# Splitting the early expert weights sooner, moving lambda's last step, and leaving out five filler matmuls at the end of attention 0

## The chip, the cores and the metric

The kernel runs on the 8 cores of one Trainium2 chip, one sequence of 256 tokens on each core, without any exchange between cores. The metric is the device time in microseconds (us) of the slowest core. The time before is the median of three runs.

## What is computed

Two transformer layers on x of shape 256 x 256 for each core, each with a conditioned norm (shift, scale and gate come from a product of a condition vector with `wmod`). Layer 0 is a 16-head attention with rotary positions and a mixture of 16 experts of width 176, of which 6 are taken for each token. Layer 1 is a "differential" attention and a feed-forward of width 1024. Cut to what the change touches:

```python
# layer 0, end of the attention
y = softmax(q @ k.T / 4) @ v
x = x + gate0a * (y @ wo.T)                     # kernel: (gate0a * wo) is formed once
# layer 0, experts (22 tiles of 128 hidden columns; layer 1's feed-forward: 8 more)
y = sum_e cw[:, e] * ((silu(h @ w_gate[e].T) * (h @ w_up[e].T)) @ w_down[e].T)
# layer 1, attention
lam = exp(sum(lambda_q1 * lambda_k1)) - exp(sum(lambda_q2 * lambda_k2)) + LAMBDA_INIT
out = (softmax(s1) - lam * softmax(s2)) @ v
```

## The kernel before

Each engine has its own list of instructions, written out by hand, and waits on semaphores where it needs another's work. The order inside one engine's list is therefore fixed.

**Weights.** The 30 tiles of weights (22 for the experts, 8 for the feed-forward) come by DMA into 4 raw slots (`weights_load`, on SyncE). Each raw tile t is split into a high part (`weights_hi`, L759 on ScalarE or L761 on GpSimd) and a low part (`weights_lo`, L767, always GpSimd). The load of tile t waits until the low part of tile t-4 is done, since it reuses its slot. The first six tiles (`EARLY_SPLITS`) are split on GpSimd alone, the others have ScalarE's high part. GpSimd splits tiles 0 to 2, then turns the table `which` into floats (L1752), then waits for `gate0a` and multiplies the output weights of attention 0 by it (`gate_weights`, L495, four blocks, one for each group of heads), and only then splits tiles 3 to 5. It next works for the experts, whose tile 6 waits for ScalarE.

**End of attention 0.** TensorE works through 16 heads, in four groups. `values(g)` (L595) weighs the values of group g, which needs the exponentials of its four heads (ScalarE, L670). VectorE then copies the sums (`copy_sums`, L707), ScalarE takes logarithm and exponential of the negative (L674, L679), VectorE scales (`scale_out`, L714), and `project(g)` (L608) multiplies by the gated output weights and adds up in `y`. `project(3)` ends the sum, in two row tiles, and VectorE adds each to x (L474). Then come the norm (bn_stats L236, bn_aggr L240, logarithm and exponential L254 and L257, normalised rows L245), its transposes on TensorE (L265), h (L272, L279), the router and the experts.

`keep_clock` (L107) issues filler matmuls on a bf16 tile of zeros, which nothing reads. Three of them stand between `project(0)` and `values(3)`, two between `project(2)` and `project(3)`.

**Between layer 0 and layer 1's attention.** After the norm of layer 1, TensorE makes queries, keys and values (L308, three products for each of two row tiles, then the values), VectorE finishes the gate (`gate_vector`, L200, L203, L206), then lambda (`neg_lam`, L1815, one number for each partition, from the two numbers of `lam_exp`), then rotates queries and keys in `qkv_vector_rotate` (products L343 to L345 from PSUM and the table, sums L349) for row tile 0 and row tile 1. The first product on row tile 0 needs TensorE's second product (`qk_done` 1), the products on row tile 1 need its sixth (`qk_done` 4). ScalarE writes the stacks (L390, L392), copies values (L362) and transposed rows (L445); GpSimd writes the low parts (L404, L407); TensorE transposes (L434). In this stretch GpSimd also makes the low part of tile 26 (L767).

**Layer 1's attention.** 24 chunks. VectorE takes the maxima of chunk r (`max_of(r)`, L1333 and L1335) twelve chunks ahead of the chunk m that the others work on. `neg_lam` is first used in `scale_set(1)` (L1347), in the step m = 10 of this loop.

Of the kernel before, what the change touches and what calls it, by code (L numbers as in the profile page):

```python
# [103 lines left out]
def keep_clock(pe, c, bank, count):  # L104

    for _ in range(count):
        pe.matmul(c.ps[:, bank, :], c.warm[:, 0:P], c.warm[:, :], start=True, stop=True)  # L107
# [383 lines left out]
def gate_weights(g, c, o, f, mo):  # L491

    if f == 0:
        g.wait_ge(mo.sems.gate_ready, mo.i + 1)
    g.tensor_tensor(c.wo[:, f, :], c.wo[:, f, :], mo.gate[:], ALU.mult).then_inc(o.wo_gated, 1)  # L495
# [23 lines left out]
def key0_bank(h):  # L519
    return 1 - h % 2 if h < LATE0 else (4, 5, 0, 1)[(h - LATE0) % 4]  # L520
# [20 lines left out]
def attention0_tensor(pe, c, q, o, mo, next_mo):  # L541
# [59 lines left out]
    def project(g):  # L601
        pe.wait_ge(o.scaled, g + 1)
        pe.wait_ge(o.wo_gated, g + 1)
        if g == 0:

            pe.wait_ge(o.max_placed, 2 * GROUPS)
        for t in range(BT):
            mm = pe.matmul(ps[:, y0_bank(t), 0:D], c.o[:, g, t * P:(t + 1) * P], c.wo[:, g, :],  # L608
                           start=(g == 0), stop=(g == GROUPS - 1), skip_group_check=True)
            if g == GROUPS - 1:  # L610
                mm.then_inc(o.y_done, 1)
# [16 lines left out]
    for h in range(HEADS):  # L628
        if h < LATE0:
            keys(h)  # L630
        if h in TURN_AT:
            turn_maxima(1 + TURN_AT.index(h))
        if h == LATE0 - 1:
            keys(h + 1)
        if LATE0 <= h + 1 and h + 2 < HEADS:
            keys(h + 2)
        if h + ROWS_AHEAD0 < HEADS:
            rows(h + ROWS_AHEAD0)
        if h in VALUES_AT:
            g, kt = divmod(VALUES_AT.index(h), BT)  # L640
            values(g, (kt,))
        if h in (2, 3):
            gate_tensor(pe, c, mo, h - 2, h - 1)
        if h == PROJECT_AT:
            project(0)

            pe.wait_ge(o.exp_done, HEADS - 3)
    keep_clock(pe, c, key0_bank(HEADS - 4), 3)
    values(GROUPS - 1)
    for g in range(1, GROUPS - 1):  # L650
        project(g)
    keep_clock(pe, c, key0_bank(HEADS - 4), 2)
    project(GROUPS - 1)


def attention0_scalar(a, c, o, next_mo):
# [107 lines left out]
def weights_lo(g, w, t):  # L764
    g.wait_ge(w.hi_done, t + 1)
    wait_from_one(g, w.used, t - W_SLOTS + 1)
    g.tensor_tensor(w.lo[t % W_SLOTS][:], w.raw[:, t % RAW_SLOTS, :], w.hi[t % W_SLOTS][:].bitcast(F32), ALU.subtract)\  # L767
        .then_inc(w.lo_done, 1)
# [307 lines left out]
MOMENTS0, AVERAGE0, SPREAD0, VARIANCE0, RSTD0 = 18, 19, 19, 20, 21  # L1076

LATE = 15
GATED_AFTER = (6, 9, 12, 15)


def set_at(m, after):

    n, rest = divmod(m - after, 3)
    return n if rest == 0 and 0 <= n < SETS else None
# [236 lines left out]
    rstd(2)  # L1322


def attention1_vector(v, c, o):
    ps = c.ps

    def max_of(r):
        p, i = divmod(r, 3)
        bank = ps[:, ROW_BANKS[r % 3], :]  # L1330
        v.wait_ge(o.scores_done, r + 1)
        if i < 2:
            v.tensor_reduce(o.maxima[p][:, 1, i:4:2], by_half(bank), AX.X, ALU.max).then_inc(o.max_done, 1)  # L1333
        else:
            v.tensor_reduce(o.maxima[p][:, 0, :].rearrange("p (s h) -> p h s", s=2),  # L1335
                            bank.rearrange("p (h s n) -> p h s n", h=2, s=2), AX.X, ALU.max).then_inc(o.max_done, 1)
# [64 lines left out]
    for m in range(CHUNKS):  # L1401
        if m + ROWS_AHEAD1 < CHUNKS:
            max_of(m + ROWS_AHEAD1)
        n = set_at(m, SCALE_AFTER)
        if n is not None:
            scale_set(n)
        n = set_at(m, TAKE_AFTER)
        if n is not None and n % 2 == 1:
            take_group(n // 2)
        if m == MOMENTS0:  # L1410
            moments(0)
        if m == SPREAD0:
            spread(0)
# [47 lines left out]
def program(nc, args):  # L1461
    with ExitStack() as stack:
# [264 lines left out]
        @block.gpsimd  # L1727
        def _(g):
            for t in range(BT):

                g.memset(c.q_stack[t][:], 0.0).then_inc(q0.stacks_set, 1)
                g.memset(c.k_stack[t][:], 0.0).then_inc(stack_cleared, 1)
                g.wait_ge(stack_cleared, t + 1)
                g.memset(c.k_stack[t][:, 0:(STACK + 1) * (HEADS - 1) + 1:STACK + 1], -1.0).then_inc(q0.stacks_set, 1)
            g.memset(c.ones[:], 1.0).then_inc(fills, 1)
            g.memset(v0[:, :, :, HW:VT], 1.0).then_inc(fills, 1)
            for m in c.maxima:
                g.memset(m[:], 0.0).then_inc(fills, 1)

            g.wait_ge(norm0a.sems.xn_done, BT)  # L1740
            g.memset(c.which[:].bitcast(F32), 0.0).then_inc(c.which_cleared, 1)
            g.memset(c.cw_rows[:].bitcast(F32), 0.0).then_inc(c.which_cleared, 1)
            g.wait_ge(consts_in, 16)
            g.wait_ge(rest_in, 16)
            g.tensor_copy(c.ident_bf[:], c.ident).then_inc(bf_done, 1)
            g.tensor_copy(c.mask_bf[:], c.consts[:, C_MASK:C_MASK + 2 * P]).then_inc(bf_done, 1)
            g.wait_ge(q0.q_lo, BT)
            for t in range(EARLY_SPLITS):
                if t == 3:
                    g.wait_ge(c.which_cleared, 2)  # L1750
                    g.wait_ge(which_in, 16)
                    g.tensor_copy(c.which[0:2 * E, :], which_raw).then_inc(c.which_done, 1)  # L1752
                    g.wait_ge(wo_in, 16)
                    for f in range(GROUPS):
                        gate_weights(g, c, o0, f, mo0a)
                weights_hi(g, w, t, False)
                weights_lo(g, w, t)
            for t in range(EARLY_SPLITS, LATE_SPLITS):
                weights_lo(g, w, t)
            for tile in range(BT):  # L1760

                g.memset(stack_view(c.k_stack[tile], 2 * KV)[:, :, 0, :], -1.0).then_inc(q1.stacks_set, 1)
            g.wait_ge(norm1a.h_done[1], norm1a.h_count)
            weights_lo(g, w, LATE_SPLITS)
            for t in range(BT):
                qkv_lo(g, c, q1, t)
            for t in range(LATE_SPLITS + 1, W_TILES):
                weights_lo(g, w, t)
            attention1_gpsimd(g, c, o1)

        @block.vector
        def _(v):
# [38 lines left out]
            norm_vector_h(v, c, norm1a)  # L1811
            for step in range(1, GATE_STEPS):
                gate_vector(v, c, mo1a, step)
            v.wait_ge(lam_step, 3)
            v.scalar_tensor_tensor(c.neg_lam[:], lam_exp[:, 1:2], -LAMBDA_INIT, lam_exp[:, 0:1], ALU.add, ALU.subtract)\  # L1815
                .then_inc(lam_step, 1)
            v.wait_ge(rest_in, 16)
            for t in range(BT):
                qkv_vector_rotate(v, c, q1, t)
            qkv_copies(v, c, q1, "dve", 0, len(q1.plan))  # L1820
            v.wait_ge(lam_step, 4)
            attention1_vector(v, c, o1)

            add_vector(v, c, o1, lambda t: c.ps[:, y1_bank(t), 0:D])
            norm_vector(v, c, norm1b, lambda t: v.wait_ge(o1.x_added, t + 1))
# [109 lines left out]
```

## Time and profile before

| | |
|---|---|
| median of three runs | 190.94 us (190.9 to 191.09) |
| profiled execution, its own time | 191.0 us |
| span of its slowest core (first to last instruction) | 188.9 us (core 3) |
| spans of all cores | 187.7 to 188.9 us |
| mean granted TensorE clock | 0.996 to 1.000 of full |
| TensorE busy | 174.3 us, 92% of the span |
| VectorE, ScalarE, GpSimd busy | 120.7, 106.3 and 93.5 us |
| load of a weight tile (384 KB), issue to landing, median | 5.0 us |

The difference of 2.1 us between time and span lies before the first and after the last instruction. In the rows PE is TensorE, PEld its loads of weights, DVE VectorE, ACT ScalarE and POOL GpSimd. All rows are of core 3 unless they say otherwise, and their times count from the start of the span.

### The profile page before, as it was taken

What the parts mean: (1) busy time and instruction counts of PE and PEld (TensorE: products, weight loads), DVE (VectorE), ACT (ScalarE), POOL (GpSimd) and SP (SyncE); (2) the same over time, 40 slices, a digit from 0 to 9 for tenths busy, and PEclk for the clock granted to TensorE, in tenths of its full rate; (3) what the DMA queues carried; (4) which work ended last, traced back from release to release, by engine and by line L of the source; (5) the groups of instructions that cost most, each with busy time, mean ns of one, the idle gap of its engine ahead of it and who ended that gap; (6) DMA issues with size and microseconds to landing.
All of it is one profiled execution on the core that took longest, in us unless ns stands there. A gap on an engine that the chain in (4) does not pass through costs nothing.

```text
span 188.9 us, 3917 instructions; the slowest of 8 cores (187.7 to 188.9 us)
## 1 busy us (share of the span) xinstructions
PE 174.3 (92%) x1386; PEld 138.3 (73%) x1386; DVE 120.7 (64%) x308; ACT 106.3 (56%) x232; POOL 93.5 (49%) x97
## 2 busy tenths in 40 slices
PE   7798999899799999999999997798999888999992
PEld 2355896456499999999998786565665555789982
DVE  5528896743767666555555899798664566655543
ACT  4327968692358666666666318915666873254340
POOL 8821992079408888888884045492366740000000
PEclk9999999999999999999999999999999999999999
DMA  4799642002502699889998000000000000000001
GB/s 112 206 304 309 208 142 71 3 2 83 149 18 68 156 253 257 249 234 265 266 272 251 25 0 0 3 2 2 1 5 1 4 2 0 3 0 0 3 0 56
DMA packets 9458, 18.82 MB, mean 100 GB/s; under 512 B 1440, under 2 KB 4288, under 8 KB 9440
## 3 DMA queue, kind: packets, MB, share of 16 engines
q1 hardware_dynamic: 9152, 18.24, 34.3%
q10 hardware_dynamic: 288, 0.34, 0.5%
q8 instruction: 11, 0.18, 0.4%
q14 instruction: 7, 0.06, 0.1%
HBM read 18.28 MB, written 0.26 MB: 98 GB/s over the span
## 4 chain that ended last, share of the span: by engine, by line
PE 71%; DVE 9%; ACT 7%; DMA 5%; issue 4%; SPq 1%; POOL 1%; DVEq 0%; ACTq 0%; POOLq 0%
PE ps L827 21%; PE ps L868 10%; PE ps L1178 5%; DMA wmod<-in_wmod 4%; PE ps L107 3%; PE ps L153 3%; PE ps L595 2%; PE ps L1167 2%; PE ps L308 2%; PE ps L583 2%; PE ps L549 2%; PE ps L608 2%; PE ps L1128 2%; PE ps L1211 2%; PE ps L434 2%
## 5 line engine op out<-in xcount | busy, mean ns | idle before, releaser
L767 POOL TENSOR_TENSOR w_lo<-w_raw,w_hi 128x768 fp32r<-128x768 f32 x30 | 55.3, 1849 | 25.6 <-ACT w_hi L759 17.3
L827 PE MATMUL ps<-q_rows,w_hi 128*128 128x256 f32 x240 | 44.5, 284 | 0.0
L827 PEld LDWEIGHTS ps<-q_rows,w_hi 128*128 128x128 f32 x240 | 37.4, 192 | 0.4 <-issue 0.4
L827 PE MATMUL ps<-q_rows,w_lo 128*128 128x256 f32 x120 | 33.7, 283 | 0.0
L868 PE MATMUL ps<-w_hi,q_rows 128*128 128x256 f32 x120 | 26.2, 285 | 0.5 <-DVE q_rows L912 0.5
L759 ACT ACTIVATE w_hi<-w_raw 128x768 fp32r<-128x768 f32 x24 | 20.0, 844 | 9.3 <-PE ps L868 9.3
L827 PEld LDWEIGHTS ps<-q_rows,w_lo 128*128 128x128 f32 x120 | 23.0, 192 | 0.0
L868 PEld LDWEIGHTS ps<-w_hi,q_rows 128*128 128x128 f32 x120 | 20.7, 191 | 0.9 <-DVE q_rows L912 0.9
L904 DVE TENSOR_TENSOR ps<-probs,ps 128x256 f32<-128x256 f32 x22 | 9.4, 429 | 17.9 <-PE ps L857 17.8
L107 PE MATMUL ps<-warm 128*128 128x512 bf16 x58 | 18.6, 420 | 1.3 <-DVE warm L1773 1.3
L1438 POOL TENSOR_SCALAR_AFFINE_SELECT probs<-probs 128x256 f32<-128x256 f32 (+1 forms) x24 | 11.7, 490 | 13.5 <-ACT probs L1281 13.4
L880 ACT ACTIVATE probs<-ps 128x256 f32<-128x256 f32 x30 | 11.5, 384 | 11.7 <-PE ps L827 11.7
L899 DVE TENSOR_TENSOR probs<-probs,ps 128x256 f32<-128x256 f32 x30 | 12.6, 420 | 7.9 <-ACT probs L880 6.3
L1281 ACT ACTIVATE probs<-ps 128x512 f32<-128x512 f32 x24 | 13.7, 584 | 6.1 <-PE ps L1167 5.4
L868 PE MATMUL ps<-w_lo,q_rows 128*128 128x256 f32 x60 | 17.0, 283 | 0.0
L700 DVE TENSOR_REDUCE maxima<-ps 128x2 f32<-128x512 f32 x16 | 10.5, 689 | 2.3 <-PE ps L549 2.2
L1333 DVE TENSOR_REDUCE unit_maxima<-ps 128x2 f32<-128x512 f32 x16 | 10.4, 685 | 2.0 <-PE ps L1130 1.6
L868 PEld LDWEIGHTS ps<-w_lo,q_rows 128*128 128x128 f32 x60 | 11.5, 192 | 0.0
L308 PE MATMUL ps<-w_attn,h 128*128 128x256 f32 (+2 forms) x48 | 10.9, 383 | 0.3 <-ACT h L272 0.3
L670 ACT ACTIVATE probs<-ps 128x512 f32<-128x512 f32 x16 | 9.0, 593 | 3.3 <-PE ps L583 3.2
L107 PEld LDWEIGHTS ps<-warm 128*128 128x128 bf16 x58 | 6.1, 109 | 6.1 <-issue 2.5
L308 PEld LDWEIGHTS ps<-w_attn,h 128*128 128x128 f32 x48 | 7.9, 190 | 3.6 <-issue 1.9
(179 smaller groups left out, 353.1 us busy)
## 6 DMA issues: line engine op xcount, KB each, us to landing
w_raw<-in_w_tiles SPq DMA_DIRECT2D x30, 384.0 KB, 5.0
wmod<-in_wmod SPq DMA_DIRECT2D x8, 256.0 KB, 5.7
w_attn<-in_w_attn SPq DMA_DIRECT2D x4, 320.0 KB, 6.0
w_attn<-in_w_attn SPq DMA_DIRECT2D x2, 512.0 KB, 10.1
wmod<-in_wmod SPq DMA_DIRECT2D x1, 1024.0 KB, 11.0
x_tokens<-in_x ACTq DMA_DIRECT2D x1, 256.0 KB, 3.4
w_attn<-in_w_attn SPq DMA_DIRECT2D x1, 256.0 KB, 8.4
q_rows<-max_rows SPq DMA_DIRECT2D x16, 2.0 KB
```

What stands on the lines that cost most here:

```text
L107: pe.matmul(c.ps[:, bank, :], c.warm[:, 0:P], c.warm[:, :], start=True, stop=True)
L308: mm = pe.matmul(c.ps[:, bank, at:at + hi - lo], c.h[:, k, t * P:(t + 1) * P], c.w_qkv[:, k, lo:hi], start=(k == 0), stop=(k == KD - 1))
L700: v.tensor_reduce(c.maxima[h // PER_GROUP][:, :, h:h + 1], ps[:, row0_bank(h), :].rearrange("p (q k) -> p q k", q=BT), AX.X, ALU.max).then ...
L759: eng.activation(w.hi[t % W_SLOTS][:], w.raw[:, t % RAW_SLOTS, :], ACT.Copy).then_inc(w.hi_done, 1)
L767: g.tensor_tensor(w.lo[t % W_SLOTS][:], w.raw[:, t % RAW_SLOTS, :], w.hi[t % W_SLOTS][:].bitcast(F32), ALU.subtract)\
L827: mm = pe.matmul(c.ps[:, up_bank(n), part * T:(part + 1) * T], a[:, at:at + P], b[:, k, :], start=(first and e == 0), stop=(last and e == ...
L868: mm = pe.matmul(c.ps[:, y_bank(t), 0:D], a[:, n % 2, t * P:(t + 1) * P], b[:, 2 * KD * P:], start=(n == m.first and e == 0), stop=(n == m ...
L880: a.activation(c.silu[:, n % 2, :], c.ps[:, up_bank(n), 0:T], ACT.Silu).then_inc(m.sems.silu_done, 1)
L899: v.tensor_tensor(c.act[:, n % 2, :], c.silu[:, n % 2, :], c.ps[:, up_bank(n), T:2 * T], ALU.mult)\
L1281: a.activation(c.probs[:, m % PROB_SLOTS, :], ps[:, key_bank(m), :], ACT.Exp, scale=SCALE).then_inc(o.exp_done, 1)
L1333: v.tensor_reduce(o.maxima[p][:, 1, i:4:2], by_half(bank), AX.X, ALU.max).then_inc(o.max_done, 1)
L1438: g_.affine_select(out=at, in_=at, compare_op=ALU.is_ge, fill=0.0, base=0, pattern=[[0, count], [1, P]], channel_multiplier=-1).then_inc(o ...
```

## The change

Three edits. In TensorE's list the five fillers at the end of attention 0 go, with the wait for the exponentials of head 12 that made the bank free for them. In GpSimd's list the gated output weights come behind the splits of all six early tiles instead of behind the first three. In VectorE's list lambda's last step leaves the stretch before the rotation and stands in the loop of layer 1's attention, behind `max_of(17)`.

```diff
             project(0)
-
-            pe.wait_ge(o.exp_done, HEADS - 3)
-    keep_clock(pe, c, key0_bank(HEADS - 4), 3)
     values(GROUPS - 1)
-    for g in range(1, GROUPS - 1):
+    for g in range(1, GROUPS):
         project(g)
-    keep_clock(pe, c, key0_bank(HEADS - 4), 2)
-    project(GROUPS - 1)
...
+LAMBDA_AT = 5
...
     for m in range(CHUNKS):
         if m + ROWS_AHEAD1 < CHUNKS:
             max_of(m + ROWS_AHEAD1)
+        if m == LAMBDA_AT:
+            negate_lambda()
...
                     g.tensor_copy(c.which[0:2 * E, :], which_raw).then_inc(c.which_done, 1)
-                    g.wait_ge(wo_in, 16)
-                    for f in range(GROUPS):
-                        gate_weights(g, c, o0, f, mo0a)
                 weights_hi(g, w, t, False)
                 weights_lo(g, w, t)
+            g.wait_ge(wo_in, 16)
+            for f in range(GROUPS):
+                gate_weights(g, c, o0, f, mo0a)
...
-            v.wait_ge(lam_step, 3)
-            v.scalar_tensor_tensor(c.neg_lam[:], lam_exp[:, 1:2], -LAMBDA_INIT, lam_exp[:, 0:1], ALU.add, ALU.subtract)\
-                .then_inc(lam_step, 1)
             v.wait_ge(rest_in, 16)
...
-            v.wait_ge(lam_step, 4)
-            attention1_vector(v, c, o1)
+
+            def negate_lambda():
+                v.wait_ge(lam_step, 3)
+                v.scalar_tensor_tensor(c.neg_lam[:], lam_exp[:, 1:2], -LAMBDA_INIT, lam_exp[:, 0:1], ALU.add,
+                                       ALU.subtract).then_inc(lam_step, 1)
+                v.wait_ge(lam_step, 4)
+
+            attention1_vector(v, c, o1, negate_lambda)
```

## Rows read from the trace of the kernel before

**Rows 1.** Chain that ended last, attention 0's end: start us, us, what.
```profile
41.08 1.06 PE ps L608 x4
42.14 0.65 PE ps L107 x3
...
43.79 1.93 PE ps L608 x8
45.71 0.43 PE ps L107 x2
46.14 0.45 PE ps L608 x2
```

**Rows 2.** Timeline, same stretch: start us, us, engine, line, operation [idle before].
```profile
40.86 1.08 ACT L670 ACTIVATE probs<-ps 128x512 f32<-128x512 f32 x2
...
44.79 0.42 ACT L679 ACTIVATE roped<-roped 128x256 f32<-128x256 f32 x1
...
45.23 0.42 DVE L714 TENSOR_TENSOR o<-ps,roped 128x256 f32<-128x256 f32 x1 [0.93 <-ACT roped L679]
```

**Rows 3.** Stretches: us, busy PE PEld DVE ACT POOL (instructions), PEclk, DMA share, GB/s.
```profile
41.00:46.60 5.60, 5.60 (x40) 3.78 (x37) 2.09 (x7) 2.50 (x6) 5.44 (x5) 1.00 0.19 48
46.60:52.30 5.70, 4.68 (x27) 2.97 (x27) 4.47 (x12) 1.75 (x6) 2.86 (x3) 1.00 0.53 157
```

**Rows 4.** Timeline of GpSimd, 26 to 50 us.
```profile
26.92 2.52 POOL L1752 CAST which<-o 32x2816 fp32r<-32x2816 uint8 x1
38.76 2.81 POOL L495 TENSOR_TENSOR w_attn<-w_attn,gate0a 128x256 f32<-128x256 f32 x4 [9.32 <-DVE gate0a L206]
...
47.74 1.80 POOL L767 TENSOR_TENSOR w_lo<-w_raw,w_hi 128x768 fp32r<-128x768 f32 x1
```

**Rows 5.** Timeline of GpSimd on core 4, the latest of the eight.
```profile
28.04 2.52 POOL L1752 CAST which<-o 32x2816 fp32r<-32x2816 uint8 x1
```

**Rows 6.** Timeline of VectorE, normalised rows of layer 0's second norm, first half.
```profile
48.91 0.78 DVE L245 TENSOR_SCALAR ln_xn<-x_tokens,ln_moments,ln_rstd 128x256 f32<-128x256 f32 x1 [0.46 <-ACT ln_rstd L257]
```

**Rows 7.** Timeline around lambda's last step, VectorE and GpSimd.
```profile
109.45 0.42 DVE L206 SCALAR_TENSOR_TENSOR gate1a<-gate_sign,gate_size 128x256 f32<-128x256 f32 x1
109.49 2.05 POOL L767 TENSOR_TENSOR w_lo<-w_raw,w_hi 128x768 fp32r<-128x768 f32 x1 [7.79 <-DVE h L279]
109.79 1.77 DVE L1815 SCALAR_TENSOR_TENSOR neg_lam<-lam_exp 128x1 f32<-128x1 f32 x1
111.48 0.55 DVE L343 TENSOR_TENSOR probs<-ps,consts_t 128x384 f32<-128x384 f32 x1
...
114.01 0.55 DVE L343 TENSOR_TENSOR probs<-ps,consts_t 128x384 f32<-128x384 f32 x1
...
115.73 0.97 DVE L349 TENSOR_TENSOR roped<-probs 128x384 f32<-128x384 f32 x1
```

**Rows 8.** Instructions of three lines: durations ns min/median/max, starts, form.
```profile
L245 DVE TENSOR_SCALAR ln_xn<-x_tokens,ln_moments,ln_rstd x8: 401/412/779, 7.1 to 165.2; 128x256 f32<-128x256 f32 x8
...
L1390 DVE SCALAR_TENSOR_TENSOR gn_bias<-gn_minus_mean,gn_scale,gn_wb x4: 215/219/220, 154.9 to 161.1; 128x1 f32<-128x1 f32 x4
...
L206 DVE SCALAR_TENSOR_TENSOR gate0b<-gate_sign,gate_size x1: 817/817/817, 66.7 to 66.7; 128x256 f32<-128x256 f32 x1
```

**Rows 9.** Timeline of TensorE, products for queries, keys, values.
```profile
109.68 0.59 PE L308 MATMUL ps<-w_attn,h 128*128 128x256 f32 x2
...
112.72 0.59 PE L308 MATMUL ps<-w_attn,h 128*128 128x256 f32 x2
...
113.15 1.05 PE L308 MATMUL ps<-w_attn,h 128*128 128x128 f32 x8
```

**Rows 10.** Timeline of ScalarE after the rotation of row tile 0.
```profile
115.54 1.21 ACT L445 ACTIVATE k_pad<-ps 64x512 fp32r<-64x512 f32 x2
116.79 0.42 ACT L390 ACTIVATE k_stack<-roped 128x256 fp32r<-128x256 f32 x1
```

**Rows 11.** Timeline of VectorE in layer 1's attention, step m = 8.
```profile
139.23 0.69 DVE L1335 TENSOR_REDUCE unit_maxima<-ps 128x4 f32<-128x512 f32 x1 [1.30 <-PE ps L1136]
```

More of the change, by code:

```diff
@@ L1322, in attention1_scalar, with attention1_vector @@
     rstd(2)
-def attention1_vector(v, c, o):
+def attention1_vector(v, c, o, negate_lambda):
     ps = c.ps
```

## The prediction

> **What bounds the kernel now.** I read the page first: TensorE is busy for 92% of the span (the table above), so most of the time can only be won where TensorE's order waits or does work that nobody needs. The change touches three such places, so I read the chain that ended last there, then the timelines of the engines beside it.
>
> At attention 0's end the chain is TensorE alone: `project(0)` to 42.14, three fillers of 0.65 us together, `values(3)` to 43.79, `project(1)` and `project(2)` for 1.93, two fillers for 0.43, then `project(3)`, whose first half (0.45) frees VectorE's add at 46.6 [rows 1]. The reader is to see that 1.08 us of fillers stand in the chain itself. In the stretch of 5.60 us TensorE is busy for 5.60 us [rows 3].
>
> After it comes the norm, where VectorE, ScalarE and TensorE follow each other, and each delay counts. The first half of the normalised rows took 0.78 us [rows 6].
>
> Between the layers, VectorE is the chain: `gate1a` ends at 109.87, lambda's step runs from 109.79 to 111.56, and the rotation starts at 111.48 [rows 7]. A step on one number for each partition took 1.77 us; the same kind of instruction on the same shape takes 0.22 us elsewhere [rows 8].
>
> **Edit 1, no fillers.** `values(3)` needs all 16 exponentials, which are done at 40.86 + 1.08 = 41.94 [rows 2], before `project(0)` ends at 42.14. So it starts 0.65 us earlier, and all behind it. The last scaling, behind ScalarE's inverse (44.79 to 45.21), then ends at 45.23 + 0.42 - 0.65 = 45.00 [rows 2], while `project(2)` ends at 45.71 - 0.65 = 45.06 [rows 1]. Thus `project(3)` can start at 45.06 instead of 46.14: 1.08 less. But the two arrive within 0.06 us of each other, so that any delay in ScalarE's or VectorE's steps is paid at once, and TensorE's pipeline will stand open for a moment there. I take 1.0 us, with 0.65 as the lower end (the second filler pair had covered a wait after all) and 1.08 as the upper.
>
> The fillers keep the clock up. In this stretch the granted clock is 1.00, that is 2.4 GHz, with TensorE busy throughout [rows 3]; without the fillers the real work closes up and leaves no gap of more than a tenth, so I cost this at nothing. The Trainium skill speaks against taking work away here: its page "TensorE: Matmul & The Clock Gate", section "Part 1: The HAM clock gate", says that half clock is the default and only activity releases it. By that rule it is activity that counts, not fillers as such; what it would cost is among the rivals.
>
> **Edit 2, GpSimd's order.** GpSimd ends the table `which` at 29.44, then waits 9.32 us for `gate0a`, and starts the gated weights at 38.76; the three splits behind them end at 49.54 [rows 4]. These splits take 49.54 - 41.57 = 7.97 us. Put first, they run from 29.44 to about 37.5, inside the wait, with 1.3 us to spare, and the gated weights stay where they are. Their raw tiles had to be there: tile 5's load is freed by the low part of tile 1, tile 4's by that of tile 0, both done before 26.92 [rows 4], and a load takes 5.0 us (the table), so they are there by 32 us, when tile 4's split begins. On core 4 `which` starts 1.12 us later [rows 5]; there the splits end at about 38.5 and could hold `gate0a` back for some tenths. `project(0)` needs only the first of the four blocks, at 38.76 + 0.7 = 39.5, and starts at 41.08 [rows 1]: 1.6 us of slack, so no cost. The loads of tiles 7 to 9 are freed some 12 us earlier, in a stretch without other loads; nobody waits for them, and SyncE still waits for attention 0's end before tile 10.
>
> What is won lies later. The last split ran from 47.74 to 49.54 [rows 4], and VectorE's normalised rows, started at 48.91, took 0.78 us until 49.69 [rows 6]; the median of the eight such instructions is 0.41 us, and this one is the longest [rows 8]. VectorE waited for GpSimd. With GpSimd idle from 41.6 on, 0.78 - 0.41 = 0.37 us go, and they lie on the chain (the transposes follow at once). Lower end 0.3, upper 0.4.
>
> **Edit 3, lambda.** Lambda's step ended 0.02 us after GpSimd's low part of tile 26 (109.49 + 2.05 = 111.54) [rows 7]. It reads two columns in SBUF. `gate0b`, two SBUF inputs too, made while GpSimd split the experts' tiles, took 0.82 us instead of the 0.42 of `gate1a` [rows 7, 8]. So it is GpSimd's operation that it waited out, not its own work. The products L343 have one input in PSUM and should not wait. The Trainium skill's page "SBUF — State Buffer", section "Who interferes with whom", has the same rule: a VectorE instruction with two SBUF inputs and a GpSimd instruction that reads SBUF shut each other out for a whole instruction, and one with at most one SBUF input does not. By that rule, the trace agrees: 1.77 against 0.22 us.
>
> With lambda's step gone, what is late next is TensorE. The second product's last matmul starts about 109.90 and ends at 109.68 + 0.59 = 110.27 [rows 9], so L343 starts at about 110.35 instead of 111.48: 1.13 less for row tile 0. Row tile 1 needs the sixth product, done at 112.72 + 0.59 = 113.31; its first L343, now at 114.01, starts at 113.38, 0.63 less [rows 7]. Its sum L349, 1.72 us behind, then falls to 115.10; it took 0.97 us where 0.55 is its own time (as L343's, same size) because GpSimd's low parts stood in the way [rows 7], and these come earlier too, so it ends at about 115.65 instead of 116.70. ScalarE: the values need TensorE's last product, done at 113.15 + 1.05 = 114.20 [rows 9], so they can't start before 114.27; TensorE's first transposes come behind that product and take some 0.5 us, so the copies start at about 114.75 instead of 115.54, and the second stack at 116.0 instead of 116.79: 0.79 less [rows 10]. From there on everything in this stretch hangs on ScalarE, GpSimd, TensorE and VectorE in turn, as before. I take 0.8 us; 0.63 and 1.13 are the ends.
>
> In its new place lambda's step costs VectorE 0.22 us [rows 8], plus at most one of GpSimd's short cuts. Behind it in VectorE's order stand the maxima of chunk 18, for which TensorE's rows of chunk 20 wait. There VectorE itself waits 1.30 us for TensorE [rows 11], which covers it; without that cover it would be 0.2 to 0.8 us, once. Its user comes five steps later. The wait behind it is on VectorE's own result, below 0.1 us.
>
> **Sum.** 1.0 + 0.37 + 0.8 = 2.17 us. The expert stage between is paced by TensorE and moves as a whole. The profiled execution took 191.0 us, 0.06 above the median, so 188.8 by it and 188.75 by the median: 188.8 us. The bounds together: 0.65 + 0.3 + 0.63 = 1.6 and 1.08 + 0.4 + 1.13 = 2.6 us, thus 188.3 to 189.4.
>
> **Rivals.**
> - *The stall moves on.* The 1.77 us are something that hits whatever VectorE does at that moment, such as L343. For it: all eight cores show the long step. Against it: the two coincidences with GpSimd's end, and `gate0b`. Time: edit 3 gives nothing, 191.0 - 1.37 = 189.6 us.
> - *A wait takes the place of the fillers.* `project(3)` waits for the last scaling, or `gate0a` is held back by the new splits on the late cores, so that edit 1 gives 0.5 instead of 1.0: 189.3 us.
> - *The clock falls (slower).* Without five fillers the stretch after attention 0, where TensorE is busy for 4.68 of 5.70 us [rows 3], drops to 1.2 GHz. Its 4.68 us of work then take as long again, less the 1.02 us in which it is idle: 3.7 us more, 191.0 - 2.2 + 3.7 = 192.5 us. It decides as soon as more than 2.2 us of work on the chain run at half clock. Against it: the idle time of this stretch is the same before and after, the granted clock was 1.00 in it [rows 3], and what goes before it stays solid work.
> - *Nothing comes through.* Each edit lies on the chain of the slowest core; for no change at all the gain would have to be lost in the expert stage (by loads, say) or in layer 1's attention. 190.9 us.
>
> **Chances.** The forecast 0.75; the stall moves on 0.08; the wait at `project(3)` 0.09; the clock 0.04; nothing 0.04. A measurement of this kernel can tell 0.2%, 0.4 us, from no change. The first three are faster: 0.92; same 0.04; slower 0.04. The range 188.2 to 189.8 holds the forecast's bounds and the two partial cases and leaves out about 0.12.
>
> **What would show it.** In the changed profile: no L107 between 41 and 46 us; `project(2)` and `project(3)` with a gap below 0.1 us; VectorE's first add at about 45.6; GpSimd's splits between 29.4 and 37.5 and nothing from 41.6 on until the experts; both halves of L245 at 0.41 us; L343 starting about 0.5 us after the end of L206; the first rows of layer 1's attention 2.2 us earlier than 121.5; L1815 at 0.2 to 0.3 us among the maxima. I am wrong if L343 or L349 becomes as long as lambda's step was, if the granted clock falls between 46 and 56 us, or if the gated weights start later than 39.5.

## The result, and the profile after

The changed kernel takes 189.03 us (median of 4 runs, 188.51 to 189.47) against 190.92 (190.87 to 191.09): a ratio of 0.9896, 95% interval 0.9881 to 0.9911. The profiled execution took 189.47 us. In a few executions of any of these kernels the cores of one die show a lower clock and the time is some per cent longer; the ratios are of the others. The forecast was 188.8 and the rival with a wait in the place of the fillers 189.3, so the number lies between the two; one step of the forecast missed, and the cores show where. This is the view of the cores of the changed kernel (span of each, mean granted clock):

```profile
core 0: 187.2 us, clock 0.998
...
core 3: 186.5 us, clock 0.998
core 4: 187.4 us, clock 0.999
core 5: 185.5 us, clock 1.000
```

Cores 4 and 0 are 0.9 and 0.7 us above any other (the next stands at 186.5), and they set the time. To compare cores I cut each one's span at four instructions that it has in every version: VectorE's copy of `shift0a` early on, the first addition of the attention output to `x_tokens` (L474), the last step of `gate1a` (L206), and the first rows of layer 1's attention. The times in the table are differences of starts read from the timelines, in us:

| kernel, cores | `shift0a` to first addition | to `gate1a` | to first rows | to the end |
|---|---|---|---|---|
| before, all | 36.2 | 62.84 | 12.07 | 67.3 |
| after, cores 1, 2, 3, 5, 6 | 35.4 to 35.5 | 62.46 | 11.11 | 67.3 |
| after, core 7 | 35.59 | 62.45 | 11.10 | 67.6 |
| after, core 4 | 36.36 | 62.46 | 11.11 | 67.3 |
| after, core 0 | 36.64 | 62.46 | 11.11 | 67.3 |

A free core, one of the five in the second row, gained 0.82 + 0.38 + 0.96 = 2.16 us, where 1.0 + 0.37 + 0.8 = 2.17 was forecast. Cores 0 and 4 lost the first term and 0.44 and 0.16 us more.

Lines of kernel.py behind the fillers shift by a few from version to version: in the changed kernel the scaling is L709, the early splits L756 and L762, and lambda's step L1819.

**Attention 0's end on a free core.** This is the chain of core 3 (start us, us, what), which answers to [rows 1]:

```profile
40.79 1.06 PE ps L608 x4
41.85 1.00 PE ps L595 x16
42.85 1.93 PE ps L608 x8
44.78 0.00 issue
44.78 0.71 PE ps L608 x2
45.49 0.02 issue
45.52 0.42 DVE x_tokens L474
```

No filler is left and nothing stands between the products, but `project(3)`'s first half takes 0.71 us where it took 0.45.

**The same place on core 4**, the slowest. Its chain:

```profile
37.99 0.04 DVE gate0a L206
38.03 0.09 issue
38.11 0.02 DVEq L101
38.13 1.52 issue
39.65 0.42 DVE o L709
40.08 0.14 issue
40.21 0.64 PE ps L595 x8
```

The chain calls 1.52 us "issue", time for which it knows no cause. The timelines know it. VectorE on core 4, then GpSimd on core 4 and on core 3 (start us, us, engine, line, operation, idle before):

```profile
37.99 1.74 DVE L206 SCALAR_TENSOR_TENSOR gate0a<-gate_sign,gate_size 128x256 f32<-128x256 f32 x1
39.65 0.41 DVE L709 TENSOR_TENSOR o<-ps,roped 128x256 f32<-128x256 f32 x1
```

```profile
20.86 0.83 POOL L756 CAST w_hi<-w_raw 128x768 fp32r<-128x768 f32 x1 [2.90 <-DMA w_raw<-in_w_tiles]
...
37.62 1.83 POOL L762 TENSOR_TENSOR w_lo<-w_raw,w_hi 128x768 fp32r<-128x768 f32 x1
39.88 2.79 POOL L495 TENSOR_TENSOR w_attn<-w_attn,gate0a 128x256 f32<-128x256 f32 x4 [0.43 <-DVE gate0a L206]
```

```profile
19.12 0.84 POOL L756 CAST w_hi<-w_raw 128x768 fp32r<-128x768 f32 x1 [0.97 <-DMA w_raw<-in_w_tiles]
...
35.86 1.83 POOL L762 TENSOR_TENSOR w_lo<-w_raw,w_hi 128x768 fp32r<-128x768 f32 x1
38.47 2.81 POOL L495 TENSOR_TENSOR w_attn<-w_attn,gate0a 128x256 f32<-128x256 f32 x4 [0.78 <-DVE gate0a L206]
```

On core 4 the first raw weight tile landed 1.74 us later (20.86 against 19.12), so all six splits came later. The sixth ran from 37.62 to 39.45, `gate0a`'s last step started inside it and took 1.74 us instead of 0.42, until 0.28 us after the split's end. Behind it in VectorE's list stands `scale_out(0)` (L709), and TensorE's `values(2)` waits for that. The gated weights, for which I had counted slack, start at 39.88, and `project(0)` needs the first of their four blocks (0.70 us each) only at 41.8: there was slack left. They start later than the 39.5 that the prediction named as a sign of being wrong, here and on core 0 (39.60).

**The norm and the layer boundary**, VectorE of core 4, which answers to [rows 6, 7, 11]:

```profile
48.87 0.73 DVE L245 TENSOR_SCALAR ln_xn<-x_tokens,ln_moments,ln_rstd 128x256 f32<-128x256 f32 x2 [0.46 <-ACT ln_rstd L257]
...
109.02 0.42 DVE L206 SCALAR_TENSOR_TENSOR gate1a<-gate_sign,gate_size 128x256 f32<-128x256 f32 x1
109.96 0.56 DVE L343 TENSOR_TENSOR probs<-ps,consts_t 128x384 f32<-128x384 f32 x1 [0.52 <-PE ps L308]
...
134.08 0.69 DVE L1331 TENSOR_REDUCE unit_maxima<-ps 128x4 f32<-128x512 f32 x1 [1.64 <-PE ps L1132]
134.69 0.15 DVE L1819 SCALAR_TENSOR_TENSOR neg_lam<-lam_exp 128x1 f32<-128x1 f32 x1
```

Both halves of L245 take 0.73 us together (the pair took 1.10). L343 follows L206's end by 0.52 us where it was 1.61 [rows 7]. Lambda's step takes 0.15 us in its new place. ScalarE's copy of the second stack, 6.92 us behind `gate1a`'s end in [rows 10], comes 6.04 behind:

```profile
115.48 0.42 ACT L390 ACTIVATE k_stack<-roped 128x256 fp32r<-128x256 f32 x1
```

Two stretches of core 4 answer to [rows 3], with the same columns. The granted clock stays at its upper level, 2.4 GHz, though TensorE's busy and idle time aren't the same as before (5.00 of 5.70 us busy in the second stretch, where it was 4.68):

```profile
40.00:45.50 5.50, 5.29 (x46) 3.17 (x46) 2.24 (x10) 3.73 (x9) 2.67 (x4) 1.00 0.24 73
45.50:51.20 5.70, 5.00 (x25) 2.96 (x24) 3.70 (x12) 1.74 (x6) 0.00 (x0) 1.00 0.00 0
```

### The profile page after: what moved, and what is told of

The parts are those of the page before. It is cut to its first block, busy times and chain, and to the rows that moved or that the text cites. A ratio compares the mean times of both kernels' runs of the same rounds, so it can differ in the third digit from the quotient of the medians.

```text
span 187.4 us, 3902 instructions; the slowest of 8 cores (185.5 to 187.4 us)
## 1 busy us (share of the span) xinstructions
PE 173.5 (93%) x1376; PEld 137.9 (74%) x1381; DVE 119.7 (64%) x308; ACT 106.5 (57%) x232; POOL 93.6 (50%) x97
## 4 chain that ended last, share of the span: by engine, by line
PE 71%; DVE 10%; ACT 7%; issue 5%; DMA 5%; SPq 1%; POOL 1%; DVEq 0%; ACTq 0%; POOLq 0%
PE ps L822 22%; PE ps L863 10%; PE ps L1174 5%; DMA wmod<-in_wmod 4%; PE ps L153 3%; PE ps L107 3%; PE ps L308 3%; PE ps L1163 2%; PE ps L608 2%; PE ps L549 2%; PE ps L1124 2%; PE ps L595 2%; PE ps L1207 2%; PE ps L434 2%; PE ps L852 1%
## 5 line engine op out<-in xcount | busy, mean ns | idle before, releaser
L762 POOL TENSOR_TENSOR w_lo<-w_raw,w_hi 128x768 fp32r<-128x768 f32 x30 | 55.4, 1853 | 32.0 <-ACT w_hi L754 23.7
L107 PE MATMUL ps<-warm 128*128 128x512 bf16 x48 | 16.1, 440 | 1.4 <-DVE warm L1771 1.3
```

## The experiments

Twelve runs follow: ten new versions, one of them measured twice, and the changed kernel once more. Those of one group shared a chip and the runs of the kernel before. "Moved" is against that group's own before.

**One edit at a time, and a first remedy** (before: 190.95).

Only the fillers gone:

```diff
             project(0)
-            pe.wait_ge(o.exp_done, HEADS - 3)
-    keep_clock(pe, c, key0_bank(HEADS - 4), 3)
     values(GROUPS - 1)
-    for g in range(1, GROUPS - 1):
+    for g in range(1, GROUPS):
         project(g)
-    keep_clock(pe, c, key0_bank(HEADS - 4), 2)
-    project(GROUPS - 1)
```

> The kernel before with edit 1 alone (the five fillers and their wait gone). Lock theory (GpSimd's last early split, which starts at a time set by gate0a and not by the fillers, holds VectorE's normalised rows L245 until it ends): project(3) ends 0.83 us earlier, but L245 then starts at 48.1 and still ends at 49.7, with a duration of about 1.6 us; time 190.9, no gain (at most 0.1). Rival, the gains simply add (0.83 us of the profile after belong to edit 1 by itself): 190.1.

Measured: 193.23 us (192.87 to 193.56), ratio 1.0113 [1.0084, 1.0142]: slower than before by 2.3 us. Neither 190.9 nor the rival's 190.1 came out; the hold of L245 did, and something besides. The first addition comes 0.5 to 0.8 us sooner, and L245 then gives 0.8 us back, on every core. VectorE and GpSimd of core 3:

```profile
47.51 1.90 DVE L245 TENSOR_SCALAR ln_xn<-x_tokens,ln_moments,ln_rstd 128x256 f32<-128x256 f32 x2 [0.46 <-ACT ln_rstd L257]
```

```profile
47.13 1.80 POOL L762 TENSOR_TENSOR w_lo<-w_raw,w_hi 128x768 fp32r<-128x768 f32 x1
```

The norm moved forward, the last split did not: L245 waits for the split's end. `gate1a` then came 63.62 us behind the first addition instead of 62.84, no gain. On cores 3 and 7 it was 66.24 and 66.29, another 2.6 us, and the stretches of core 3 say why:

```profile
47.00:49.70 2.70, 0.89 (x6) 0.44 (x5) 1.95 (x3) 0.62 (x4) 1.86 (x2) 1.00 0.52 146
49.70:52.00 2.30, 2.30 (x13) 1.69 (x11) 1.60 (x4) 0.98 (x2) 0.00 (x0) 0.65 0.66 171
52.00:56.00 4.00, 4.00 (x20) 4.00 (x20) 2.65 (x17) 1.90 (x3) 0.00 (x0) 0.50 0.00 0
56.00:58.00 2.00, 2.00 (x14) 1.97 (x14) 0.15 (x1) 0.12 (x1) 0.00 (x0) 0.69 0.00 0
```

TensorE was busy for 0.89 of 2.70 us, waiting for L245; then the granted clock was 0.50 (1.2 GHz) from 52 to 56 us, with work on the chain. This is the rival "the clock falls", at 2.6 us on the cores that it hits (priced at 3.7). In each of the six executions two to five cores have a mean clock of 0.98 and a span of 189.8 us or more, and the others 0.997 or more. Of the versions without the fillers, only this one, which lacks edit 2 and has nothing in their place, shows it. On this chip a single core with 0.98 to 0.99 also turns up now and then in versions with the fillers (3 of the 12 executions of the next one, 2 of the 12 of the one behind it, 2 of the 23 of the kernel before), always one core at a time.

Only GpSimd's order:

```diff
-                    g.wait_ge(wo_in, 16)
-                    for f in range(GROUPS):
-                        gate_weights(g, c, o0, f, mo0a)
                 weights_hi(g, w, t, False)
                 weights_lo(g, w, t)
+            g.wait_ge(wo_in, 16)
+            for f in range(GROUPS):
+                gate_weights(g, c, o0, f, mo0a)
```

> The kernel before with edit 2 alone (all six splits ahead of the gated weights). Theory: L245 falls to 0.41 us on every core and gains 0.37; but on cores where the table which is late, gate0a takes 1 to 2 us, and with it scale_out(0), and since values(2) waits for scale_out(0) to free its bank, these cores lose about 1 us up to the first add. The slowest core decides: 190.5 where none of the late cores is hit, up to 191.4 where one is; median 190.6 to 191.2, with more spread from run to run than before. Rival, the slack of 1.6 us at project(0) covers the delay of gate0a: 190.55 in every run.

Measured: 190.82 us (12 runs, 190.4 to 193.51), ratio 1.0 [0.9975, 1.0025]. In the trace L245's pair is at 0.74 us and `gate1a` 62.46 us behind the first addition on every core: the 0.38 is there, below what this interval resolves. L206 took 0.62 to 0.98 us on three cores, held by the split, and the first addition came 0.2 us late on one of them (36.40 us behind `shift0a`) and on time on the other two. So the expected median held, but no core was held by the 1 to 2 us expected, and the rival's 190.55 isn't excluded. (Core 0 of this profile isn't read: its clock was 0.72 from 10 to 20 us, ahead of anything the edit touches.)

Only lambda's step moved:

```diff
-            v.wait_ge(lam_step, 3)
-            v.scalar_tensor_tensor(c.neg_lam[:], lam_exp[:, 1:2], -LAMBDA_INIT, lam_exp[:, 0:1], ALU.add, ALU.subtract)\
-                .then_inc(lam_step, 1)
...
+        if m == LAMBDA_AT:
+            negate_lambda()
```

> The kernel before with edit 3 alone (lambda's last step among the maxima). Theory: the stretch from gate1a to the first rows of layer 1's attention falls from 12.07 to 11.11 us, the rest stays: 190.0. Rival, it gains only because the earlier edits shifted VectorE against GpSimd: a long L343 or L349 appears, and the time is 190.5 or more.

Measured: 190.25 us (12 runs, 189.66 to 209.01), ratio 0.9962 [0.9934, 0.9989], 190.0 expected. The first rows come 11.11 us behind `gate1a` on every core, 0.96 sooner; the stretches ahead of it are as before. So the three alone moved +2.3, about 0 and -0.7 us, and together -1.9: edit 1 needs edit 2. (No run has edits 1 and 2 without 3; edit 3 acts 60 us behind them.)

The changed kernel with the sixth split behind the gated weights:

```diff
+                if t == EARLY_SPLITS - 1:
+                    g.wait_ge(wo_in, 16)
+                    for f in range(GROUPS):
+                        gate_weights(g, c, o0, f, mo0a)
                 weights_hi(g, w, t, False)
                 weights_lo(g, w, t)
-            g.wait_ge(wo_in, 16)
-            for f in range(GROUPS):
-                gate_weights(g, c, o0, f, mo0a)
```

> The changed kernel, with tile 5's split alone left behind the gated weights (tiles 0 to 4 ahead). Theory: GpSimd is done with tile 4 at about 35 us and never holds gate0a (0.42 us on all eight cores); the remaining split runs from about 41.5 to 44.2, before the norm, so L245 stays at 0.41. From shift0a to the first add 35.4 us on every core; time 188.6 to 188.8 with a spread of about 0.3 from run to run. Rival, the spread of the changed kernel comes from the start of the program alone: 189.0, with the same spread of 1 us.

Measured: 189.0 us (five runs from 188.41 to 189.25, one of 204.04), ratio 0.9883 [0.9848, 0.9919]. L206 is at 0.42 us on all eight cores and the first addition 35.4 to 35.5 us behind `shift0a` on seven (35.74 on core 2). The place is mended, but the time is the rival's 189.0 and not 188.6 to 188.8, and the interval overlaps that of the changed kernel (0.9881 to 0.9911): no gain in time is shown. In the profiled execution core 2 lost 1.2 us in the expert stage, where ScalarE waited 2.45 us for a late weight load. The sixth split frees a load later in this version, so it may be the edit's; only this core shows it, and no run settles it.

**Place against order** (before: 190.67, another chip).

The kernel before without the five fillers, and with five more where four stood behind `project(3)`:

```diff
-            keep_clock(pe, c, 2, 4)
+            keep_clock(pe, c, 2, 9)
```

> The kernel before with the five fillers moved from between the projections to behind project(3) (nine instead of four there, 1.1 us more of TensorE's work in the stretch in which it waits for the norm). With edit 1 alone two to five of the eight cores had the granted clock at 0.50 from about 50 to 57 us, behind a pause of TensorE in which L245 waited for GpSimd. Theory: it was the longer pause, and fillers there keep the clock: granted clock 1.00 from 49 to 58 us on all cores, first add 0.8 us earlier than before, L245's pair 1.9 us, from the first add to gate1a 63.6 us on every core, time 190.9, as before. Rival: the clock falls since the fillers between the projections are gone, wherever others stand: clock 0.50 on some cores again and 193.2.

Measured: 190.79 us (190.53 to 190.91), ratio 1.0005 [0.9996, 1.0014], all clocks at 0.995 or more. L245's pair is at 1.90 us and the 0.8 us are given back, as with only the fillers gone, but TensorE's pause is short and the clock stays in all 11 executions, as expected. TensorE of core 3, the first matmuls behind the norm, in "only the fillers gone" and then here:

```profile
49.14 0.76 PE L265 MATMUL ps<-consts_t,ln_xn 128*128 128x128 f32 x4 [1.81 <-DVE ln_xn L245]
```

```profile
48.59 0.76 PE L265 MATMUL ps<-consts_t,ln_xn 128*128 128x128 f32 x4 [0.75 <-DVE ln_xn L245]
```

The pause falls from 1.81 to 0.75 us, and with it go 2.2 us of the time (2.3 against 0.1 us over each one's own before). The same instructions on core 3 of the kernel before, and then of the changed kernel:

```profile
49.75 0.76 PE L265 MATMUL ps<-consts_t,ln_xn 128*128 128x128 f32 x4 [1.01 <-DVE ln_xn L245]
```

```profile
48.29 0.76 PE L265 MATMUL ps<-consts_t,ln_xn 128*128 128x128 f32 x4 [0.65 <-DVE ln_xn L245]
```

The changed kernel with the last step of `gate0a` (L206) moved behind `scale_out(0)` and `copy_sums(1)`:

```diff
-    for step in range(GATE_STEPS):
+    for step in range(GATE_STEPS - 1):
         gate_vector(v, c, mo, step)
     scale_out(0)
     for g in range(1, GROUPS):
         copy_sums(g)
+        if g == 1:
+            gate_vector(v, c, mo, GATE_STEPS - 1)
         scale_out(g)
```

> The changed kernel, with the last step of gate0a (the one with two inputs in SBUF, L206) moved behind scale_out(0) and copy_sums(1) in VectorE's list; all six splits stay ahead. Theory: the harm on late cores came from scale_out(0) standing behind gate0a, and values(2) waiting for it; now nobody waits for gate0a but GpSimd: from shift0a to the first add 35.4 us on all eight cores, whatever L206 takes, gated weights from about 39.5; time 188.8, at most 189.1. Rival: project(0) waits for the gated weights, which now start a microsecond later, and all cores lose 0.3 to 1: 189.3 or more.

Measured: **188.38 us** (188.3 to 188.66), ratio 0.988 [0.9866, 0.9894]. L206 starts at 38.0 to 38.9 us, behind the last split, and takes 0.41 on every core; the first addition comes 35.4 to 35.7 us behind `shift0a` on all eight. It moved 2.29 us: the 2.17 forecast, and 0.1 more, are there once the late cores have them too. The move has a price that doesn't show here: the gated weights come later, and between the end of their first block and `project(0)` 0.47 us of slack are left on every core, where the changed kernel had 1.18 to 1.53.

The changed kernel with the last three of the six early splits made 1.4 us later, by two clears of tiles (128x768) on GpSimd; and the same with L206 moved as above:

```diff
                     g.tensor_copy(c.which[0:2 * E, :], which_raw).then_inc(c.which_done, 1)
+                    for slot in (6, 7):
+                        g.memset(w.lo[slot][:].bitcast(F32), 0.0).then_inc(delayed, 1)
```

> The changed kernel with two memsets of 128x768 on GpSimd (about 1.5 us together, of slots not yet in use) ahead of tile 3's split, so that the last split meets gate0a on every core. Theory: L206 takes 1.2 to 2.3 us on all cores, the way from shift0a to the first add grows from 35.4 by that time less 0.3 and less its own 0.4, to 36.0 to 37.0; time 189.8 to 190.4. Rival, the slack of 1.6 us at project(0) hides it: 189.0.

Measured: 189.11 us (189.09 to 189.21), ratio 0.9917 [0.9903, 0.9931], 0.73 us above the version before it. L206 is now long on all eight cores (0.64 to 1.99 us), and the first addition comes 35.7 to 36.6 us behind `shift0a`. Lateness of the splits is enough to make the loss on any core, and a longer hold makes a larger one (L206 at 1.99, 1.55 and 1.31 us: first addition at 36.63, 36.17 and 35.94 to 36.02). The time is the rival's, though, and not 189.8 to 190.4: against its own before this version moved 1.56 us and the changed kernel 1.8 to 1.9. The slowest core sets the time, and in the changed kernel that core is mostly held already.

> The same two memsets together with the move of L206 behind scale_out(0) and copy_sums(1). Theory: GpSimd is just as late, but what stood behind L206 no longer does; 35.4 to 35.8 us from shift0a to the first add, time 188.8 to 189.3, so nearly all of what splits_late loses comes back. Rival, GpSimd's own lateness (the gated weights) is what costs: as splits_late.

Measured: 188.76 us (188.32 to 188.93), ratio 0.9894 [0.988, 0.9908], 0.35 us below the version before it. Four cores have L206 at 0.41 or 0.42, three at 0.6 to 1.05, and core 2 at 2.01 us, since there the splits are later still. The first addition comes 35.4 to 35.7 us behind `shift0a` on six cores, as expected. On core 5 it comes at 36.16, by a delay that lies ahead of the gate's first step and whose cause is open, and on core 2 at 36.73. Core 2 shows within 2 us which instructions are held. Its VectorE, then its GpSimd:

```profile
36.80 0.42 DVE L709 TENSOR_TENSOR o<-ps,roped 128x256 f32<-128x256 f32 x1
37.64 0.01 DVE L702 LOAD_MASK_SELECT roped<-ps  x1 [0.43 <-PE ps L595]
37.64 0.45 DVE L702 STREAM_SHUFFLE roped<-ps 128x256 f32<-128x256 f32 x1
37.98 2.01 DVE L206 SCALAR_TENSOR_TENSOR gate0a<-gate_sign,gate_size 128x256 f32<-128x256 f32 x1
39.91 0.41 DVE L709 TENSOR_TENSOR o<-ps,roped 128x256 f32<-128x256 f32 x1
```

```profile
36.98 0.82 POOL L758 CAST w_hi<-w_raw 128x768 fp32r<-128x768 f32 x1
37.87 1.83 POOL L764 TENSOR_TENSOR w_lo<-w_raw,w_hi 128x768 fp32r<-128x768 f32 x1
```

The scaling and the shuffle, with no more than one input in SBUF each, run at their usual lengths, the shuffle beside GpSimd's cast and the start of its subtraction. L206, with two inputs in SBUF, is held to the subtraction's end. What this core loses here isn't lost behind L206 on VectorE, where `scale_out(1)` (the last line) starts only some 0.3 us late. It is lost at the gated weights. GpSimd and TensorE of core 2:

```profile
40.13 2.78 POOL L495 TENSOR_TENSOR w_attn<-w_attn,gate0a 128x256 f32<-128x256 f32 x4 [0.43 <-DVE gate0a L206]
```

```profile
40.96 1.10 PE L608 MATMUL ps<-w_attn,o 128*128 128x256 f32 x4 [1.16 <-DVE o L709]
```

The first gated block ends at 40.86, and `project(0)`, which has waited for 1.16 us, starts 0.10 us later. (The profile names the scaling L709, but `project(0)` needs only the one that ended at 37.22.) Core 7 waits there for 0.21 us in the same way. So the rival of this version, that the gated weights cost, is true on the core with the latest splits: the move of L206 is a remedy as long as the 0.47 us of slack last.

**Who is held, and the better version once more** (before: 190.78, a third group).

The kernel before with lambda's step ahead of the last two steps of the gate:

```diff
-            for step in range(1, GATE_STEPS):
-                gate_vector(v, c, mo1a, step)
+            gate_vector(v, c, mo1a, 1)
             v.wait_ge(lam_step, 3)
             v.scalar_tensor_tensor(c.neg_lam[:], lam_exp[:, 1:2], -LAMBDA_INIT, lam_exp[:, 0:1], ALU.add, ALU.subtract)\
                 .then_inc(lam_step, 1)
+            for step in range(2, GATE_STEPS):
+                gate_vector(v, c, mo1a, step)
```

> The kernel before, with lambda's last step placed one instruction earlier: ahead of the gate's last two steps instead of behind them. In the kernel before, the step begins 0.04 us behind the start of GpSimd's subtraction of tile 26's low part and lasts 1.77 us, until that subtraction ends; the gate step L206 just ahead of it took 0.42 us. Theory (the VectorE instruction that meets GpSimd's subtraction is held, whichever it is): lambda's step, now clear of the subtraction, takes 0.15 to 0.3 us, and the instruction that now stands where it stood, the last step of the gate (L206), is held in its place and takes some 1.8 us; the expert stage's end to the first rows of layer 1 stays at about 12.1 us and the time at 190.9, within 0.3. Rival (lambda's step is itself long, since it reads operands of 128x1 that came from ScalarE): it stays at about 1.77 us where it now stands, L206 at 0.4, the time 190.9 again but the durations tell it apart.

Measured: 189.8 us (189.53 to 189.88), ratio 0.9944 [0.993, 0.9959]. Neither expectation held for the time: it is 1 us faster than before. The expectation also had a start wrong: by [rows 7] it is L206 that lies 0.04 us from the subtraction's start, ahead of it, and lambda's step begins 0.30 us behind it. VectorE and GpSimd of core 4:

```profile
107.59 0.15 DVE L1814 SCALAR_TENSOR_TENSOR neg_lam<-lam_exp 128x1 f32<-128x1 f32 x1
107.70 0.42 DVE L203 TENSOR_TENSOR gate_size<-gate_size,ps 128x256 f32<-128x256 f32 x1
108.16 0.42 DVE L206 SCALAR_TENSOR_TENSOR gate1a<-gate_sign,gate_size 128x256 f32<-128x256 f32 x1
109.10 0.56 DVE L343 TENSOR_TENSOR probs<-ps,consts_t 128x384 f32<-128x384 f32 x1 [0.52 <-PE ps L308]
```

```profile
108.21 2.06 POOL L767 TENSOR_TENSOR w_lo<-w_raw,w_hi 128x768 fp32r<-128x768 f32 x1 [7.79 <-DVE h L279]
```

Lambda's step is at 0.15 us, so the rival (it is long by itself) is out. But L206 wasn't held: it had begun 0.05 us before the subtraction, and it was GpSimd that took 2.06 us instead of 1.83, so on all eight cores (a lead of 0.04 to 0.05 us, 2.05 to 2.06 us). Whoever began first wasn't held. Moving one instruction by two places gives all that edit 3 gives (the first rows 11.11 us behind `gate1a`).

> The changed kernel with both remedies: the sixth early split behind the gated output weights, and the gate's last step (L206) behind scale_out(0) and copy_sums(1). Theory: either remedy alone already takes the split off VectorE's path to scale_out(0), so both together give what one gives: the first addition of the attention output 35.4 us behind the first shift on nearly all cores, L206 at 0.42 us, the time 188.4 within 0.3, 0.6 us under the changed kernel. Rival (late tile 5 moves the stall to the first layer's maxima or starves a later weight tile): the stretch from the first addition to layer 1's gate grows over 62.5 us, and the time is 188.8 or more.

Measured: 188.69 us (188.6 to 188.75), ratio 0.9888 [0.9874, 0.9903]; L206 at 0.41 and the first addition at 35.4 to 35.7 us on all cores. Both remedies together are no better than L206 moved alone (188.5, below).

> The changed kernel once more, beside the two versions with a remedy on the same chip. Theory: one to three of the eight cores have their last early split still running when L206 starts, L206 takes 0.6 to 2.0 us there and those cores' first addition comes up to 1.2 us late; the time is 188.9 within 0.3 and spreads by up to 1 us from run to run. Rival (the split of the other measurement was an accident): all cores at 35.4 us and the time 188.4, as with the remedies.

Measured: 189.02 us (188.63 to 189.3), ratio 0.9899 [0.9883, 0.9916]. This time cores 2, 4 and 6 have L206 at 1.94, 1.26 and 2.07 us and the first addition at 36.55, 35.87 and 36.67; the other five are at 35.4 to 35.7. Core 2 is the slowest.

> The changed kernel with the gate's last step (L206) behind scale_out(0) and copy_sums(1), once more, on the same chip as the changed kernel. Theory (L206 held by the last early split costs the late cores up to 1.2 us): 188.4 within 0.2, 0.5 us under the changed kernel, and a narrower spread. Rival (the difference was one of chips): the same as the changed kernel within 0.2 us.

Measured: **188.5 us** (188.49 to 188.59), ratio 0.988 [0.9865, 0.9895]. The changed kernel's runs beside it don't reach below 188.63. This version beats both kernels: by 2.28 us the kernel before, by 0.5 us the changed one (four runs of each, whose ranges lie 0.04 us apart).

## Why the prediction was right, and where it failed

**The forecast of 2.17 us** is the gain of a free core, 2.16 us, and of the version with L206 moved, 2.28. That the sum came out to 0.01 us is luck: edit 1 gave 0.18 us less than its term and edit 3 gave 0.16 more. The changed kernel gives 1.8 to 1.9, as two or three of its cores come late. This is the second half of the rival "a wait takes the place of the fillers", which I had priced at 0.5 us and given, with its first half, 0.09. The first half, a wait of `project(3)`, is true in small (edit 1 below).

**The failed step** is in edit 2: the late splits "could hold `gate0a` back for some tenths. `project(0)` needs only the first of the four blocks ... 1.6 us of slack, so no cost". The hold was foreseen, its reach wasn't. I asked who uses the result of the held instruction (GpSimd's gated weights, which had slack) and not who stands behind it on VectorE (`scale_out(0)`, `copy_sums(1)`), whose user `values(2)` had none. And I took core 4's lateness from one execution and as an exception; the landing of the first raw tile differed by 1.74 us between two cores of one profile, where I had reckoned with 1.12, and the hold hit cores 0 and 4 in one execution, 2, 4 and 6 in the next. What counts is the end of the last split against the start of L206, and that start moves too: in the second profile it lies between 36.71 (core 6) and 37.65 us. The slowest core is one of these in both profiles. Shown: by delaying the splits (the first addition late on all cores), by moving L206 (on time on all cores, and 0.5 us of the time) and by moving the sixth split (35.4 to 35.7 us on all cores, without a gain in time that the runs resolve). The 1.6 us of slack at `project(0)` are mostly there in the changed kernel (1.18 to 1.53 measured). They are used up only where the splits are made later still: `project(0)` waits there for 0.24 us on core 3 with the clears alone, and for 0.21 and 1.16 us on cores 7 and 2 with L206 moved as well.

**Edit 1 was mis-sized**, 1.0 forecast, 0.82 measured. The second pair of fillers had mostly covered a wait: `project(3)` can't start before the last scaling ends, at 44.72 on core 3 of the changed kernel, and the first addition comes 0.80 us behind it; in the kernel before it came about 0.95 behind (45.65 to 46.6 [rows 1, 2]), with the fillers in between. So this pair gave 0.16 us, not 0.43, and 0.65 + 0.16 = 0.81. I had let `project(3)` begin at once with its first half at 0.45 us; behind an open wait it takes 0.71.

**Edit 2's gain** is as forecast: 0.38 against 0.37, from L245 freed of the split. GpSimd ends its gated weights at 40.6 to 42.7 us on the eight cores and runs nothing in L245's stretch.

**Edit 3** gave 0.96 against 0.8, within the bounds. The second stack's copy came 0.88 us sooner where I had worked out 0.79. That GpSimd's subtraction held lambda's step, and not its own length, is shown from both sides: 0.15 us in two other places, neither of which overlaps a subtraction. The Trainium skill's page "SBUF — State Buffer", section "Who interferes with whom", says that the one that issues first has the shared ports for its whole instruction and the other blocks; by that rule, the trace agrees (L206 0.42 and GpSimd 2.06 us with L206 first, L206 2.01 and GpSimd 1.83 with GpSimd first). The section's clause that an instruction with at most one SBUF input doesn't contend is stated for what is outside VectorE's two-port modes, a condition that the prediction left out. As the prediction puts the clause, the trace doesn't bear it out: L245, with one 128x256 input in SBUF, was held (its pair 1.90 against 0.73 us). Had I used the section's order clause, L206 in front of GpSimd's subtraction by 0.04 us [rows 7] would have told me that it isn't held there.

**The clock** stayed up, as forecast, but I had the reason only in part. I argued that the real work closes up, and took the idle time of the next stretch for given. It isn't: with the fillers gone alone, L245's longer wait lengthens TensorE's pause from 1.01 to 1.81 us, and the clock falls on two of eight cores of the profile. With edit 2 beside it the pause is 0.65 us, and no execution of the changed kernel has a core below 0.995. So edit 1 costs no clock here because edit 2 shortens that pause. The terms were added as if independent; measured alone, the first has the other sign.

**The chances.** The other rivals are out: the stall didn't move on (L343 is at 0.56 us), and something did come through.

Left open: why the raw tile lands late on some cores, why only some cores lose the clock behind the same pause, and whether late weight loads in the expert stage add to the spread from run to run (one core of one profile showed 1.2 us of it).

## What to carry to other kernels

When an instruction may be held, ask two questions: who needs its result, and what stands behind it in its engine's list. Here the second was the dearer one, and an instruction whose result has slack belongs behind those that have none, as far as the slack reaches. With many cores, judge a margin against the latest core of several executions, and test edits that meet in one stretch together as well as alone, since one may only pay, or only be safe, with the other.

## What the runs showed of the hardware

- A VectorE `TENSOR_SCALAR` with one 128x256 SBUF input and its two numbers per partition in SBUF is held by GpSimd's subtraction too (pair of L245 0.73 us free, 1.10 and 1.90 held), as are steps with two SBUF tensors (L206: 0.42, up to 2.07).
- The hold works both ways and went by who began first in every case read here; a lead of 0.04 to 0.05 us was enough for L206 to keep its 0.42 us, and 0.11 us the other way made it 2.01.
- Clock and fillers: a pause of 1.81 us in a stretch busy for 0.89 of 2.70 us was followed by 1.2 GHz on two cores of eight, at 2.6 us each, and by 2.4 GHz on the other six, which had the same pause; with more fillers and a pause of 0.75 us the clock was 2.4 GHz on all.
